# Two of four dt times u products moved from VectorE to GpSimd in a selective-scan kernel

### What is the reference?

```python
dt = jax.nn.softplus(jnp.einsum('blr,er->ble', dt_in, dtw) + dtb)
def step(h, inp):
    dt_t, B_t, C_t, u_t = inp
    dA = jnp.exp(dt_t[..., None] * A)
    h = dA * h + (dt_t * u_t)[..., None] * B_t[:, None, :]
    return (h, jnp.einsum('ben,bn->be', h, C_t))
y = jnp.moveaxis(ys, 0, 1) + u * Dp
```

### Which lines change?

In full preparations VectorE makes dt times u of chunks 0 and 1 only. GpSimd makes chunks 2 and 3 in one operation of 128 x 1,024 elements, in its order of work after its product of step 11 (done in step 12) and ahead of the injection that it makes in step 13. It waits for dt and u of all chunks and for VectorE's two products, so that the count of `dtu_made` stays in order.

```diff
--- before.py
+++ after.py
@@ -45,6 +45,7 @@
 DIAGONALS = len(DIAG_GROUPS)
 AHEAD = 3
 
+POOL_DTU, DTU_CHUNKS = 12, slice(2, EC)
 POOL_REST = 10
 SPREAD_AHEAD = 1
 
@@ -228,6 +229,11 @@
     return part == 1 and preparation(v) == "full"
 
 
+def dtu_by_pool(v, c):
+
+    return preparation(v) == "full" and c >= DTU_CHUNKS.start
+
+
 def chunk_group(k):
 
     return k // NG, k % NG
@@ -1348,6 +1354,8 @@
                                       ALU.mult).then_inc(diag_b_loaded[i], 16 // NT)
 
             def make_dtu(v, c):
+                if dtu_by_pool(v, c):
+                    return
                 dve.wait_ge(dt_made, EC * v + (c + 1 if v == 0 else 2 * (c // 2 + 1)))
                 dve.wait_ge(u_made, EC * (v + 1))
                 dve.tensor_tensor(dtu[v % 2][:, c, :], dt[v % 2][:, c, :], uu[v % 2][:, c, :],
@@ -1530,6 +1538,13 @@
                 pool.wait_ge(lost_made, EC * v + cs.stop)
                 pool.tensor_tensor(dt[h][:, cs, :], dt[h][:, cs, :], soft[:, cs, :], ALU.subtract).then_inc(rest_made, n)
 
+            def make_dtu(v):
+                pool.wait_ge(dt_made, EC * (v + 1))
+                pool.wait_ge(u_made, EC * (v + 1))
+                pool.wait_ge(dtu_made, EC * v + DTU_CHUNKS.start)
+                pool.tensor_tensor(dtu[v % 2][:, DTU_CHUNKS, :], dt[v % 2][:, DTU_CHUNKS, :], uu[v % 2][:, DTU_CHUNKS, :],
+                                   ALU.mult).then_inc(dtu_made, EC - DTU_CHUNKS.start)
+
             def root_mean_square(v):
                 pool.wait_ge(sq_made, NT * (v + 1))
                 pool.tensor_tensor(msq[:], sq[:], eps[:], ALU.add).then_inc(rs_made, 1)
@@ -1560,6 +1575,8 @@
                         inject_spread(ahead % STEPS)
                     if has_next(u) and k == POOL_REST and rest_by_pool(u + 1, 1):
                         softplus_rest(u + 1)
+                    if has_next(u) and k == POOL_DTU and dtu_by_pool(u + 1, EC - 1):
+                        make_dtu(u + 1)
                     if has_next(u) and k == ROOT_BEHIND[preparation(u + 1)]:
                         root_mean_square(u + 1)
                     if not has_next(u) and k == STEPS - NG - AHEAD:
```

### What did one profiled run look like?

One profiled execution on the slowest core, in us unless ns is written; L12 is line 12 of the kernel. 1 busy time (PEld: TensorE's weight loads), 2 busy tenths in 40 slices (PEclk: granted clock), 3 DMA queues, 4 the chain that ended last, 5 costly groups with the idle time before them and its releaser, 6 DMA issues. The chain is left out here.

```text
span 1094.8 us, 16894 instructions; the slowest of 8 cores (1083.0 to 1094.8 us)
## 1 busy us (share of the span) xinstructions
PE 977.7 (89%) x6214; PEld 796.9 (73%) x6214; DVE 845.8 (77%) x939; ACT 778.4 (71%) x1514; POOL 597.0 (55%) x200
## 2 busy tenths in 40 slices
PE   5778989998999889998999899995879969899997
PEld 2467669866897778767987679774765558788886
DVE  3796698877978698869978798869667689985414
ACT  5976886788857985888768987684636788732431
POOL 1066568756676577745875677553865028880000
PEclk9899989999999999999999999986778869999999
DMA  6700167004520147003700455011664192176000
GB/s 194 195 1 1 4 78 216 37 1 42 148 84 1 23 98 233 1 3 40 231 2 1 43 150 160 2 8 34 204 199 137 23 204 67 31 235 188 1 1 21
DMA packets 66579, 91.41 MB, mean 83 GB/s; under 512 B 44352, under 2 KB 52800, under 8 KB 59712
## 3 DMA queue, kind: packets, MB, share of 16 engines
q1 hardware_dynamic: 62832, 78.77, 29.9%
q0 software_dynamic: 3664, 11.53, 3.6%
HBM read 87.15 MB, written 3.26 MB: 83 GB/s over the span
## 5 line engine op out<-in xcount | busy, mean ns | idle before, releaser
L1525 POOL TENSOR_TENSOR hx<-hx,c_all 128x2048 f32<-128x2048 f32 x84 | 382.1, 4551 | 73.0 <-DVE hx L1379 69.2
L819 PE MATMUL bank<-diag_b,dtuT 128*128 128x128 f32 x2048 | 259.2, 285 | 24.3 <-DVE hx L1379 12.8
L819 PEld LDWEIGHTS bank<-diag_b,dtuT 128*128 128x128 f32 x2048 | 251.5, 200 | 39.0 <-issue 26.2
L1379 DVE TENSOR_TENSOR_SCAN hx<-hx,hlast,bank 128x512 f32<-128x512 f32 x192 | 230.5, 1260 | 45.7 <-PE bank L819 34.5
L1503 POOL TENSOR_TENSOR hx<-dtu,b_all 128x2048 f32<-128x2048 f32 x31 | 145.1, 4679 | 213.1 <-DVE hx L1407 93.2
L788 PE MATMUL bank<-ident,hx 128*128 128x128 f32 x1792 | 228.6, 284 | 14.0 <-POOL hx L1525 13.8
L788 PEld LDWEIGHTS bank<-ident,hx 128*128 128x128 f32 x1792 | 212.3, 147 | 27.5 <-POOL hx L1525 19.5
L1136 ACT ACTIVATE hx<-dt,aneg 128x512 f32<-128x512 f32 x336 | 213.9, 712 | 0.1
L1379 DVE TENSOR_TENSOR_SCAN hx<-hx,bank 128x512 f32<-128x512 f32 x144 | 164.6, 1201 | 48.3 <-PE bank L819 34.1
L1084 ACT ACTIVATE scaled<-dtuT,b_columns 128x128 f32<-128x128 f32 x448 | 133.8, 391 | 0.2
L1136 ACT ACTIVATE bank<-dt,aneg 128x512 f32<-128x512 f32 x112 | 73.7, 683 | 24.7 <-DVE hx L1379 24.7
(11 more groups left out here) (151 smaller groups left out, 1304.2 us busy)
## 6 DMA issues: line engine op xcount, KB each, us to landing
c_all<-bc_rows SPq DMA_DIRECT2D x28, 1024.0 KB, 11.4
diag_b<-diag_rows SPq DMA_DIRECT2D x14, 1024.0 KB, 6.8
b_all<-bc_rows SPq DMA_DIRECT2D x8, 1024.0 KB, 18.4
c_all<-h_dram SPq DMA_DIRECT2D x8, 1024.0 KB, 9.6
h_True<-h_dram POOLq DMA_DIRECT2D x2, 4096.0 KB, 21.4
win<-w_in_dram SPq DMA_DIRECT2D x4, 1024.0 KB, 14.5
c_all<-w_dram SPq DMA_DIRECT2D x3, 1024.0 KB, 10.3
w_True<-w_dram POOLq DMA_DIRECT2D x3, 1024.0 KB, 12.8
```

The lines of the kernel that those rows point to most:

```text
L819: i = pe.matmul(to, dtuT[:, t, c * P:(c + 1) * P], diag_b[DIAG_GROUPS.index(g)][:, n * NT + t, :], start=True, stop=True)
L1379: dve.tensor_tensor_scan(buf[:, n, :], buf[:, n, :], slot[n][:], start, ALU.mult, ALU.add).then_inc(scan_done, 1)
L1525: pool.tensor_tensor(buffer(u, k)[:], buffer(u, k)[:], c_all[g][:], ALU.mult).then_inc(hc_pool, 1)
```

### How long did it take before?

| | |
|---|---|
| time, median of 3 | 1089.54 us (1088.29 to 1105.66) |
| the profiled execution: time, span | 1096.56 us, 1094.8 us (core 2, the slowest) |
| spans of the cores | 1083.0 to 1094.8 us |
| TensorE busy | 977.7 us (89%) |
| VectorE busy | 845.8 us (77%) |
| ScalarE busy | 778.4 us (71%) |
| GpSimd busy | 597.0 us (55%) |

### What did the forecast say?

VectorE and TensorE were taken to share the bound from 285 to 300 us of one preparation, TensorE alone to 340. Five delays of 1.7 us give 8.5, less about 2: 1089.5 + 6.5 = 1096 us, between 1087 and 1102.

### Faster or slower?

Slower: a run takes 2.2% more time than it did.

The changed kernel takes 1113.14 us, median of 6 runs (1111.58 to 1133.83), against 1089.44 us for the kernel before (6 runs). The ratio is 1.0216, with a 95% interval of 1.0204 to 1.0229: slower by 23.7 us, where 6.5 us were forecast.

A forecast was written before the change was run, and what follows sets the result against it.

The forecast's parts named there:

- ScalarE's fixed order: ScalarE's scalings by D ahead of z's copy: last two end at 280.0 instead of 278.3 us, bank free at about 280.6.
- the price of that delay: TensorE's wait for the work bank near step 12: 1.7 us longer in each full preparation, 8.5 us for five.
- TensorE gives little of the time back: From 300 to 340 us TensorE alone is busy (38.9 of 40 us), so loss near step 12 lasts to the stage's end.
- the discount of about 2 us: Off the 8.5 us: not every preparation shows TensorE waiting for the bank, and TensorE has small gaps later.
- GpSimd's next injection: Behind GpSimd's new product: it hung on VectorE's product of step 12 already and comes no later.
- VectorE's relief: VectorE's queue sets the pace in most preparations: 5 times 1.25 us come off, 1083.5 us; no chance of its own given.

### Why was the prediction wrong?

**The main cause, which was forecast in kind: the later product of GpSimd reaches TensorE through ScalarE's fixed order.** ScalarE scales u by D for four chunks in order, each behind the dt times u of its chunk, and only then copies the first chunk of z out of the work bank into which TensorE wants to project the second. With the product at GpSimd, ScalarE waits 1.8 us more in odd preparations (of stages 1, 3 and 5) and 3.7 us more in even ones, TensorE stands still there for up to 2.9 or 4.8 us instead of at most 1.0, and everything behind it in its queue comes that much later: the injection of step 14 (the matmuls that give VectorE's scans their dt u B), for which VectorE then waits. Of the 23.7 us that the kernel lost, 18.3 lie in the four stages between the first of these preparations and the last; with only the last two scalings moved behind the copy of z, 15.7 of these 18.3 us came back.

**The step that failed: the price of that delay.** The prediction put it at 1.7 us in each of five preparations, 8.5 us, took off 2 for time that TensorE gives back, and so forecast 6.5 where 23.7 were lost; for the four stages it comes to 6.8 where 18.3 were lost. Two terms were missing, and they were the larger part.

1. *GpSimd's product does not run beside VectorE's product with C.* The prediction put GpSimd's 1,024 elements at 2.3 us, from an operation that had run beside VectorE's scans, and let both products overlap. The size was right where GpSimd starts first (2.36 us). But the one that starts second waits for the other to end: in even preparations VectorE starts 0.26 us earlier and GpSimd takes 4.23 us, so TensorE waits 4.75 us, 2.1 more than forecast; in odd ones GpSimd starts 0.06 us earlier and VectorE's product takes 4.44 instead of 2.29. With VectorE made to wait until GpSimd's product was done, the two took 2.35 and 2.29 us in the same place, and four stages became 6.4 us shorter than in the changed kernel. The Trainium skill has this in "SBUF — State Buffer", section "Who interferes with whom": "A DVE instruction with two SBUF inputs contends with a GpSimd instruction that reads SBUF"; the contention is an exclusive lock, and the order of issue decides who blocks. The trace agrees, with 4.23 and 4.44 us where 2.35 and 2.29 are the times alone. The same section of the Trainium skill says that a DVE instruction with at most one SBUF input, outside its "2-port perf modes", does not contend. The trace agrees there too: GpSimd's subtraction of 1,536 elements for the softplus took 3.45 us, the same 2.2 to 2.3 ns for each element as the 2.35 us for 1,024, beside VectorE's scans that take one of their two operands from a PSUM bank.

2. *TensorE's clock fell behind the standstill.* The prediction priced the wait as time alone. Behind the 4.75 us of standing still in stage 2 the granted clock was 0.50 on the slowest core, that is 1.2 instead of 2.4 GHz, and the z projection took 3.75 us instead of 1.95, as on seven of the eight cores. In stage 3, an odd one, it took 2.46 to 3.35 us behind a wait of 2.88; in stage 1 only two cores lost the clock. In the kernel before the wait had been 0.98 us at most, and the projection behind it took 1.95 us. With 2.6 us of the wait filled with transposes of zeros, the projection could start no earlier but took 1.96 us again in many cases; on the two cores where that held in all five preparations, four stages became 7.7 us shorter. That two levels exist stands in the Trainium skill, "TensorE: Matmul & The Clock Gate", section "What's actually happening"; the 0.50 and 1.00 in the windows of this trace agree.

The terms come near the whole for four stages: of waits 2 x 1.9 us in odd and 2 x 3.8 in even preparations, 11.4 us, and 7.7 us of clock, 19.1 against 18.3 measured. With the clock kept up, the waits alone left four stages 10.6 us longer than before (489.2 instead of 478.6).

**The step that held: TensorE gives little of the time back.** The prediction said that a lag near step 12 lasts to the end of the stage, since TensorE sets the pace there. On core 6 the four stages became 1.6, 6.8, 3.2 and 6.8 us longer, and in sum that is nearly all of the waits and the clock. Only the lag of the last full preparation was in part given back, and not on every core: its injection came 3.6 us later, and from its first product to the end that core took 0.8 us more. Four cores took 453.6 to 454.1 us for this last part, 1.3 to 1.8 more than the 452.3 of the kernel before; the slowest core, which sets the time, took 456.8, 4.5 more, and gave nothing back. With the 18.3 us of the four stages that makes 22.8 of the 23.7. So the discount of about 2 us was there on half of the cores and not in the time.

**A smaller step that missed:** GpSimd's next injection was to come no later, and it began 0.8 us later in even and 0.9 us later in odd preparations. No run isolates what that cost.

**The rival that fell: VectorE's relief.** The other way in the prediction was that VectorE's queue sets the pace, so that 1.25 us less in each preparation take the time to 1083.5 us. VectorE did start its next scans 1.2 us earlier in even preparations, and then waited for TensorE's injection. In odd ones it lost 2.15 us at the product, more than it had gained. With the last two scalings moved behind the copy of z in both kernels, the one with the move to GpSimd took 481.2 us for four stages and the one without 478.3. VectorE is not without weight, though: there the injection of step 14 came earlier than in the original kernel, and an odd stage was still 0.95 us longer than in it, as much as VectorE's product ended later (1.0 us).

What stays open: the 2.9 us of that last difference fit VectorE's later scans in odd stages (1.0 us each, two of them) and a rest of about 1 us that no run isolates. No run had the scalings out of the way and the two products kept apart without a wait on VectorE, so what the relief of VectorE alone would be worth is not shown. Why the clock fell behind a wait of 2.88 us on some cores and stages and not on others stays open too.

### What carries over to other kernels?

Before work moves from VectorE to GpSimd, look at what VectorE runs at that moment. Here both products read two operands from SBUF; they did not overlap, and the one that started second paid about the other's full length. Then follow each consumer of the moved result through its engine's fixed order to what stands behind it; here the consumer itself was in no hurry and could simply be placed later, and that alone recovers most of the loss, though it leaves no gain over the kernel before. A standstill that such a delay puts into a busy TensorE can cost more than its length, so price it also with the matmuls behind it at half clock (here 3.75 us instead of 1.95).

### What did the hardware show that was not expected?

- A lead of 0.06 us was enough for GpSimd to go first, and one of 0.26 us for VectorE: the two products exclude each other for their whole length, and the sides changed from stage to stage because of one instruction of 0.22 us. The trace shows the blocked instruction as running (4.23 or 4.44 us busy), not as waiting, so VectorE's busy time did not fall although ten of its operations were gone.
- A standstill of 2.88 us was in most cases followed by the low clock (up to 3.35 us for four matmuls instead of 1.95 in stage 3), but not in all: in stage 1 it was 1.96 us on core 2 behind 2.89. With the wait partly filled, one of 2.15 us was followed by the low clock in 8 of 13 cases (2.68 to 3.65 us). One of 0.98 us in the kernel before never was.
